# A two-layer graph attention kernel: order of VectorE's reads, of the first unit's weight splits, and of the last unit's contexts

**Trace summary.** How to read it: one execution, slowest core, us unless ns; L and a number is a source line. 1 busy time by engine, 2 the same in 40 slices (tenths; PEclk the granted TensorE clock), 3 DMA queues, 4 the chain that set the end, 5 groups by cost and what they waited for, 6 DMA issues and landing times.

```text
span 2459.0 us, 53382 instructions
## 1 busy us (share of the span) xinstructions
PE 2291.8 (93%) x21568; PEld 1804.1 (73%) x21568; DVE 1802.9 (73%) x3294; ACT 933.1 (38%) x1737; POOL 1022.2 (42%) x1056
## 2 busy tenths in 40 slices
PE   3799999999999999999879999999999999999996
PEld 2677777787777777777656777777777777778774
DVE  7677777777777677777776777776777777777776
ACT  4434333433343333334434333334343333333321
POOL 5734434434434443433644443443443443344320
PEclk8899999999999999999989999999999999999998
DMA  7243444334334433344444445444445544554531
GB/s 218 65 97 82 94 91 104 88 99 95 86 88 105 95 93 97 84 87 109 117 116 123 117 110 123 116 115 101 115 117 125 127 101 103 126 110 117 123 78 58
DMA packets 471190, 259.09 MB, mean 105 GB/s; under 512 B 416416, under 2 KB 420512, under 8 KB 470944
## 3 DMA queue, kind: packets, MB, share of 16 engines
q1 hardware_dynamic: 470944, 255.68, 42.8%
HBM read 104.60 MB, written 50.33 MB: 63 GB/s over the span
## 4 chain that ended last, share of the span: by engine, by line
PE 53%; DVE 27%; issue 7%; DMA 4%; ACT 4%; POOL 3%; SPq 2%; DVEq 0%; ACTq 0%; POOLq 0%
PE ps_a L1312 6%; PE ps_a L1316 6%; PE ps_a L1314 6%; PE ps_a L1326 3%; DVE m_lo L970 3%; PE ps_a L1330 3%; PE ps_a L1328 3%; DVE c_bn L1076 3%; PE ps_b L1312 2%; PE ps_b L1316 2%; PE ps_b L1314 2%; DVE z L1109 2%; DMA hop<-ring 2%; DVE z L1096 2%; PE ps_s L1427 2%
## 5 line engine op out<-in xcount | busy, mean ns | idle before, releaser
L531 POOL TENSOR_TENSOR ring<-xr,ring 128x384 f16<-128x384 f32 x496 | 484.2, 989 | 666.6 <-ACT ring L700 666.4
L1312 PE MATMUL ps_a<-hop,w_hi 128*128 128x256 f16 x2304 | 636.0, 276 | 51.4 <-DVE w_lo L903 21.6
L1314 PE MATMUL ps_a<-hop,w_hi 128*128 128x256 f16 x2304 | 635.7, 276 | 0.0
L1316 PE MATMUL ps_a<-hop,w_lo 128*128 128x256 f16 x2304 | 635.4, 276 | 0.0
L970 DVE TENSOR_TENSOR m_lo<-stage,m_hi 128x512 f16<-128x512 f32 x288 | 247.0, 858 | 163.7 <-ACT m_hi L741 163.7
L741 ACT ACTIVATE m_hi<-stage 128x512 f16<-128x512 f32 x288 | 180.7, 628 | 427.9 <-DVE stage L961 267.4
L1312 PE MATMUL ps_b<-hop,w_hi 128*128 128x256 f16 x1152 | 314.0, 273 | 0.0
L1314 PE MATMUL ps_b<-hop,w_hi 128*128 128x256 f16 x1152 | 314.0, 273 | 0.0
L1316 PE MATMUL ps_b<-hop,w_lo 128*128 128x256 f16 x1152 | 314.0, 273 | 0.0
L1312 PEld LDWEIGHTS ps_a<-hop,w_hi 128*128 128x128 f16 x2304 | 228.1, 99 | 96.5 <-issue 33.8
L700 ACT ACTIVATE ring<-xr 128x384 f16<-128x384 f32 x499 | 252.3, 512 | 95.3 <-DMA hop<-ring 94.9
(11 more groups left out here) (173 smaller groups left out, 5168.8 us busy)
## 6 DMA issues: line engine op xcount, KB each, us to landing
h_rows<-z SPq DMA_DIRECT2D x64, 384.0 KB, 3.1
xr<-h_rows SPq DMA_DIRECT2D x64, 384.0 KB, 3.8
res<-x_rows SPq DMA_DIRECT2D x64, 384.0 KB, 4.4
out<-z SPq DMA_DIRECT2D x64, 384.0 KB, 3.0
xr<-x_rows SPq DMA_DIRECT2D x62, 384.0 KB, 3.9
mask<-adj_rows SPq DMA_DIRECT2D x32, 256.0 KB, 2.7
hop<-ring SPq DMA_TRANSPOSE x501, 2.8
res<-w_chunks SPq DMA_DIRECT2D x12, 384.0 KB, 4.9
```

The lines of the kernel that those rows point to most:

```text
L531: nc.gpsimd.tensor_tensor(to[:, 1, :], piece_at(pair_rows(r), i), to[:, 0, :], ALU.subtract).then_inc(s_lo, 1)
L1312: nc.tensor.matmul(to, w_hi[:, w, k, at], h[:, k, :], start=(fresh and oo == 0 and k == 0), stop=False, skip_group_check=True)
L1314: nc.tensor.matmul(to, w_hi[:, w, k, at], h[:, HK + k, :], start=False, stop=False, skip_group_check=True)
L1316: ins = nc.tensor.matmul(to, w_lo[:, w, k, at], h[:, k, :], start=False, stop=(k == HK - 1), skip_group_check=True)
```

**Timings so far.**

| | before |
|---|---|
| median of 3 runs | 2462.93 us (2460.07 to 2464.01) |
| profiled execution, its own time | 2460.78 us |
| its span | 2459.0 us |
| TensorE (PE) busy | 2291.8 us, 93% |
| VectorE (DVE) busy | 1802.9 us, 73% |
| ScalarE (ACT) busy | 933.1 us, 38% |
| GpSimd (POOL) busy | 1022.2 us, 42% |
| mean granted TensorE clock | 0.981 |

**Task.**

```python
h = jnp.maximum(_layernorm(x, axis=-1), 0.0)
for l in range(2):
    m_left  = einsum('bsh,oh->bso', h, W_left[l])
    m_right = einsum('bsh,oh->bso', h, W_right[l])
    u_left  = einsum('bih,bjh->bij', h, m_left) / temper
    u_right = einsum('bih,bjh->bij', h, m_right) / temper
    u = u_left * adj_tri + u_left * diag_mask + u_right * swapaxes(adj_tri, 1, 2)
    e = exp(u) * adj
    attention = e / (sum(e, axis=2, keepdims=True) + 1e-10)
    h_lin = einsum('bsh,oh->bso', h, W_lin[l]) + b_lin[l]
    h = relu(layer_norm(matmul(attention, h_lin), ln_a[l], ln_b[l]))   # std with ddof=1, eps 1e-3
x = x + h
```

**Patch.**

`v_u4`, VectorE's read of product 5 of v's first job, moves from behind `shifted` to between `masked` and `shifted`. In unit 0 the half chunks are put into other slots. The last operand pieces of the first two pairs (S4) get a buffer of their own in `blin_bc`, whose load moves behind their transposes, and ScalarE's wait for the transposes of S3 goes. In the last unit, attention comes before `v_u4`, contexts 0 and 1 before products 3 and 4 of v, and their statistics among v's last combinations; the residual rows of the last two tiles get buffers of their own.

```diff
-        bc_flat = [a_bc[:].bitcast(F16), b_bc[:].bitcast(F16)]
+        bc_flat = [a_bc[:].bitcast(F16), b_bc[:].bitcast(F16), blin_bc[:].bitcast(F16)]
...
         first_ring += [ring[:, 0], ring[:, 1], ring[:, 2], pieces_of(mask_flat.bitcast(F16)[:, 0:H]),
-                       ring[:, 0], ring[:, 1]]
+                       pieces_of(bc_flat[2][:, 0:H]), pieces_of(bc_flat[2][:, H:2 * H])]
...
-            0: {0: (2, 0), 1: (3, 0), 2: (2, 1), 3: (3, 1), 7: (4, 0), 8: (5, 0), 9: (4, 1), 10: (5, 1),
-                13: (6, 0), 14: (7, 0), 16: (6, 1), 17: (7, 1), 18: (8, 0), 20: (8, 1)},
+            0: {0: (2, 0), 3: (3, 0), 6: (2, 1), 7: (3, 1), 8: (4, 0), 10: (5, 0), 12: (4, 1), 13: (5, 1),
+                15: (6, 0), 16: (7, 0), 17: (6, 1), 18: (7, 1), 19: (8, 0), 21: (8, 1)},
...
+        def context_banks(n, i):
+            if not is_unit(n, UNITS - 1) or i in (0, 2):
+                return [ps_c[:, h, 0:HALF] for h in range(2)]
+            if i == 1:
+                return [ps_s[:].rearrange("p g r -> p (g r)")[:, 0:HALF], ps_d[:, 0:HALF]]
+            return [ps_a[:, 0, 0:HALF], ps_b[:, 0, 0:HALF]]
+
+        def rows_of(n, i):
+            return xr[:, i % 2, :] if is_unit(n, UNITS - 1) and i >= 2 else z[:, i % 2, :]
+
+        def res_of(n, i):
+            if is_unit(n, UNITS - 1) and i >= 2:
+                return last_res[:, (i - 2) * H:(i - 1) * H]
+            return res[:, i % 2, :]
...
                 if first:
-                    for i in (A21, A22):
+                    for i in (S4, A21, A22):
                         sp.wait_ge(s_op[i], 32)
+                    sp.dma_start(blin_bc[:], b_lin[0:1, :].broadcast_to([P, H])).then_inc(s_blin, 16)
...
-            sp.dma_start(blin_bc[:], b_lin[0:1, :].broadcast_to([P, H])).then_inc(s_blin, 16)
...
             def h_hi(r, i):
                 first = r < 2
                 if first:
-                    if i == S4:
-
-                        act.wait_ge(s_op[S3], 32)
+                    pass
...
                 masked(n)
+                v_u4(n, par, 0)
                 shifted(n)
                 chunk(26)
-                v_u4(n, par, 0)
                 v_c22(n, par, 0)
...
             n, par = UNITS - 1, 1
+            attention(n)
             v_u4(n, par, 1)
             v_c22(n, par, 1)
-            attention(n)
+            c_stats(n, 0)
             v_low(n, 1, 22)
+            c_center(n, 0)
             v_c12(n, par, 1)
+            c_stats(n, 1)
             v_low(n, 1, 12)
             v_c21(n, par, 1)
+            c_center(n, 1)
             v_low(n, 1, 21)
-            for i in range(4):
-                c_stats(n, i, last_banks(i))
-                c_center(n, i, last_banks(i))
-                c_affine(n, i)
-                c_final(n, 1, i)
+            c_affine(n, 0)
+            c_final(n, 1, 0)
+            c_affine(n, 1)
+            c_stats(n, 2)
+            c_center(n, 2)
+            c_final(n, 1, 1)
+            c_stats(n, 3)
+            c_center(n, 3)
+            c_affine(n, 2)
+            c_final(n, 1, 2)
+            c_affine(n, 3)
+            c_final(n, 1, 3)
...
             n, par = UNITS - 1, 1
+            pe.wait_ge(s_z1, 4 * n)
+            context(n, 0)
+            pe.wait_ge(s_um, n + 1)
+            pe.wait_ge(s_v11, 2 * n + 2)
+            context(n, 1)
             v_p3(n, par, 1)
             v_p4(n, par, 1)
-            pe.wait_ge(s_z1, 4 * n)
-            context(n, 0, last_banks(0))
-            pe.wait_ge(s_v12, 2 * n + 2)
-            context(n, 1, last_banks(1))
-            pe.wait_ge(s_v21, 2 * n + 2)
-            context(n, 2, last_banks(2))
             pe.wait_ge(s_z1, 4 * n + 1)
-            context(n, 3, last_banks(3))
+            context(n, 2)
+            pe.wait_ge(s_v12, 2 * n + 1)
+            pe.wait_ge(s_v21, 2 * n + 1)
+            context(n, 3)
```

More of the change, by code:

```diff
@@ L106, in raw_of @@
             return t.rearrange("p (s k c) -> p s k c", s=2, k=K)
+        last_res = hops[0][:].rearrange("p o k r -> p (o k r)").bitcast(F32)
         hop_flat = hops[1][:].rearrange("p o k r -> p (o k r)").bitcast(F32)
@@ L207, in build @@
         s_res_in = [sem(f"res_in{t}") for t in range(2)]
+        s_last_res = [sem(f"last_res_in{t}") for t in range(2)]
         s_out = [sem(f"rows_stored{t}") for t in range(2)]
@@ L313, in m_part @@
             return t.rearrange("p (g r) -> p g r", r=S)
-        def last_banks(i):
-            return (ps_c, ps_a, ps_b, ps_c)[i]
+        def context_banks(n, i):
[10 more added lines that the diff above has]
+            return res[:, i % 2, :]
         block = ctx.enter_context(nc.Block())
@@ L370, in load_res @@
                     sp.wait_ge(s_w_lo, w_count(16, 3))
-                wait(sp, s_final, c - 1)
-                sp.dma_start(res[:, i % 2, :], x[bass.ds((n - NGROUP) * ROWS + TILES[i] * P, P), :]
-                             ).then_inc(s_res_in[i % 2], 16)
+                if is_unit(n, UNITS - 1) and i >= 2:
+                    sp.wait_ge(s_p[4], 5 * n)
+                else:
+                    wait(sp, s_final, c - 1)
+                sp.dma_start(res_of(n, i), x[bass.ds((n - NGROUP) * ROWS + TILES[i] * P, P), :]
+                             ).then_inc((s_last_res if is_unit(n, UNITS - 1) and i >= 2 else s_res_in)[i % 2], 16)
             def store(n, layer, i):
@@ L381, in store @@
                 dst = out if layer else h1
-                sp.dma_start(dst[bass.ds((n - layer * NGROUP) * ROWS + TILES[i] * P, P), :], z[:, i % 2, :]
+                sp.dma_start(dst[bass.ds((n - layer * NGROUP) * ROWS + TILES[i] * P, P), :], rows_of(n, i)
                              ).then_inc(s_out[i % 2], 16)
@@ L483, in _ @@
             all_units(unit)
[L484 to L491, removed]
+            for i in range(4):
+                load_res(UNITS - 1, i)
+            for i in range(4):
+                store(UNITS - 1, 1, i)
             for i in range(2):
@@ L595, in unit @@
                     c_pow(n - 1, 2)
-                for slot in (11, 12, 13):
+                for slot in (10, 11, 12, 13):
                     chunk(slot)
@@ L605, in unit @@
                     c_pow(n - 1, 3)
-                for slot in (16, 17):
+                for slot in (15, 16, 17):
                     chunk(slot)
@@ L686, in h_hi @@
                 if first:
-                    if i == S4:
-                        act.wait_ge(s_op[S3], 32)
+                    pass
                 elif r == 2 and i < RING:
-                    act.wait_ge(s_op[(S4, S4, S1)[i]], 32)
+                    act.wait_ge(s_op[(S3, S3, S1)[i]], 32)
                 elif i >= RING:
@@ L1070, in attention, with c_stats @@
                                             ALU.subtract).then_inc(s_att_lo, 1)
-            def c_stats(n, i, banks):
+            def c_stats(n, i):
                 c = 4 * n + i
@@ L1075, in c_stats @@
                 for h in range(2):
-                    nc.vector.bn_stats(c_bn[:, i % 2, h, :], banks[:, h, 0:HALF]).then_inc(s_c_bn, 1)
+                    nc.vector.bn_stats(c_bn[:, i % 2, h, :], context_banks(n, i)[h]).then_inc(s_c_bn, 1)
                 dve.wait_ge(s_c_bn, 2 * c + 2)
@@ L1080, in c_stats, with c_center @@
                                   ).then_inc(s_c_mv, 1)
-            def c_center(n, i, banks):
+            def c_center(n, i):
                 c = 4 * n + i
-                rows = z[:, i % 2, :].rearrange("p (a f) -> p a f", a=2)
+                rows = rows_of(n, i)
                 if n in (0, NGROUP) and i == 0:
                     dve.wait_ge(s_ab, 32 if n == 0 else 64)
-                if i >= 2:
+                if is_unit(n, UNITS - 1) and i >= 2:
+                    dve.wait_ge(s_lo, 16 * UNITS)
+                elif i >= 2:
                     dve.wait_ge(s_out[i % 2], 32 * n + 16)
@@ L1095, in c_center @@
                 dve.wait_ge(s_c_mv, c + 1)
-                nc.vector.scalar_tensor_tensor(rows, banks[:, :, 0:HALF], c_mv[:, i, 0:1],
-                                               a_bc[:].rearrange("p (a f) -> p a f", a=2), ALU.subtract, ALU.mult
-                                               ).then_inc(s_z1, 1)
+                if is_unit(n, UNITS - 1) and i % 2:
+                    at = slice(0, HALF)
+                    nc.vector.scalar_tensor_tensor(rows[:, at], context_banks(n, i)[0], c_mv[:, i, 0:1], a_bc[:, at],
+                                                   ALU.subtract, ALU.mult)
+                    at = slice(HALF, H)
+                    nc.vector.scalar_tensor_tensor(rows[:, at], context_banks(n, i)[1], c_mv[:, i, 0:1], a_bc[:, at],
+                                                   ALU.subtract, ALU.mult).then_inc(s_z1, 1)
+                else:
+                    nc.vector.scalar_tensor_tensor(rows.rearrange("p (a f) -> p a f", a=2), ps_c[:, :, 0:HALF],
+                                                   c_mv[:, i, 0:1], a_bc[:].rearrange("p (a f) -> p a f", a=2),
```

(32 more changed lines are left out.)

**Forecast.** The prediction took TensorE, busy 93% of the span, to set the pace behind the first unit, and VectorE to bound the last. It summed 17 + 4 + 7 = 28 us, 2462.93 - 28 = 2435 us, range 2423 to 2446 us.

**Outcome.** New time over old: 0.9947, so faster.

The change made the kernel 0.5% faster: 2450.04 us median (2445.26 to 2452.29) against 2462.93 us (2460.07 to 2464.01), five runs each, ratio 0.9947 with a 95% interval of 0.9935 to 0.9958. That is 12.9 us, less than half of the 28 us forecast. The profiled execution has a span of 2448.3 us.

What follows compares the result with a forecast made beforehand.

Steps and rivals of the forecast that it cites:

- that of the first unit: First unit: part of TensorE's stops for ScalarE's stage copies saved, most met again later; 7 us gain, the least certain term.
- The step that failed: First unit: TensorE waits 11.8 and 9.1 us for stage copies, ScalarE being held by high parts of chunks 2, 3.
- The rival that was named: First unit: respread delays GpSimd's sums of chunks 5 to 8, stalling about 30 us longer, 2472 us; chance of slower 0.02.
- The steady units: Every unit, v's first job: earlier read of product 5 shortens TensorE's 33 waits; 17 of 21 us back.
- The last unit: Last unit, VectorE the bound: attention fills 2.37 us idle, early statistics fill two 0.59 us gaps; 4 us gain.
- The ring buffer: First unit: ScalarE's 3.85 us stand for a transpose out of the ring buffer goes; counted within the 7 us.

**Why the prediction was wrong.**

**The main cause.** The sign of one term was wrong, that of the first unit. Spreading its weight splits over other slots was counted as part of a gain of 7 us; it cost 12.8 us. With the old table put back into the otherwise unchanged new kernel it took 2437.2 us (2435.0 to 2440.9) instead of 2450.0 us. In the profiled executions the masked product of unit 0 began 10.6 us later than before with the new table and 2.1 us earlier with the old one. The masked product is VectorE's first use of a unit's finished scores.

**The step that failed.** The prediction took TensorE's long stops for ScalarE's first and second stage copy (11.8 and 9.1 us) as due to the high parts of chunks 2 and 3, the weight blocks that are split in unit 0, and counted on some relief. For the first that was a wrong reading: before, the copy came at 39.05 us because ScalarE had stood 6.46 us for transposes out of the ring buffer. With the new buffer and the old table it came at 32.30 us, and TensorE's stop for it was gone, though 7.4 us of a stop for a low part came in its place. For the second the reading was right, and the new table moved that copy from 50.23 to 40.33 us. But nothing was won: the third copy stood at 58.71 us, against 58.21 us with the old table, since in both it comes behind the relu of the next rows, whose scales GpSimd computes behind the masking of a tile whose load ends only at 54 to 55 us. TensorE stopped 12.7 us for it instead of 8.7 us for the second and 2.2 us for the third, and the halves that used to be split in ScalarE's idle time before the relu were now still to do behind it.

A half chunk is not work that fits any gap: it is a link from ScalarE (high part) to VectorE (low part) to GpSimd (sums) back to ScalarE, and in its new slot links stood behind something that waited for something else. The cost by parts:

- *Chunks 2 and 3, 3.1 to 5.7 us.* Putting them back alone took the kernel from 2450.0 to 2447.0 us; with 4 to 8 near their old places they made 5.7 us. ScalarE idled 15.95 us before the relu in the changed kernel and 5.55 us with the old table; their second halves stood behind it.
- *Chunks 4 to 8, 7.2 to 9.8 us.* Putting them back near their old places took the kernel from 2450.0 to 2442.9 us; with chunks 2 and 3 at their old places they made 9.8 us. One part was followed along the chain. VectorE reached the low parts of chunk 8's first half only behind the statistics of rows that were still loading, at 113.17 us; GpSimd idled 9.29 us for them, and since GpSimd computes the next rows' scales behind these sums, ScalarE's relu began at 119.35 instead of 108.79 us (4.3 of these 10.6 us had been lost before: the low part of m that VectorE does a few steps earlier began at 105.09 against 100.83 us). Moving just these low parts ahead on VectorE gave back 5.1 us in the changed kernel and 4.5 us beside the old places of chunks 2 and 3, of which 1.5 and 3.1 us show by the masked product of unit 0.
- *How the 9.8 us divide between chunks 6 to 8 and chunks 4 and 5* stays open: by the times 8.1 and 1.7 us, by the masked product of unit 0 4.9 and 5.0 us, from one profiled execution each.

An engine that takes its work strictly in order cannot pass what waits in front. The Trainium skill says that these do (PSUM — Partial Sum Buffer, Engine vs sequencer instructions: the queues of ScalarE, VectorE and GpSimd are strict first in, first out). The trace agrees: only at 60.65 us did ScalarE take up a split whose input GpSimd had finished at 42.9 us, though it stood idle until 56.86 us.

**The rival that was named.** The prediction's way to a slower kernel was that GpSimd's sums of chunks 5 to 8 would stand behind the next pair's pieces, with 30 us. A loss in the second and third jobs was the right thing to fear, but the mechanism and the price were not. With the sums of chunk 5 moved ahead of those pieces the kernel took 2448.1 us, 2.0 us less and within the spread of the runs. Beside the old places of chunks 2 and 3 the trace shows why: ScalarE then waited 6.09 us for a row sum instead. Of the orders tried, VectorE's for chunk 8 gave back the most. The whole of the loss was less than half of the 30 us. Both the gain of 7 us and the loss of 30 us were stated without following one chunk along its chain.

**The steady units: right, a little small.** The read of product 5 ahead of the shifted sums was counted at 17 us. Alone in the kernel before it gave 21.7 us (2440.6 us, ratio 0.9915, interval 0.9900 to 0.9930), as much as all the 21.3 us of waits that it was to remove. The prediction held back 4 us for waits that would open behind it. In the changed kernel 18.9 us were won from unit 0 to unit 31, 0.61 us a unit; from unit 8 on, where the first unit no longer plays in, it was 15.5 us in 23 units, 0.67 us each. The waits for VectorE's low part before the scores, summed over 150 to 2400 us, grew from 51.3 us there to 55.7 us over 150 to 2390 us.

**The last unit: right, too large.** 4 us were counted. From the start of the last masked product to the end of the span it took 43.30 us before and 40.88 us after, 2.4 us less. The idle of 2.37 us before the read went as expected. But the contexts now stood ahead of TensorE's last products, and there TensorE waited 2.2 us for the attention's low part (2.0 us before, behind the products), and VectorE idled 1.24 us for one of these products and 0.50 us for the first context.

**The ring buffer: right in kind, smaller.** ScalarE's stop for transposes went, which was 6.46 us and not the 3.85 us of the one transpose that the prediction named, and GpSimd's sums of chunk 2 began 3.8 us earlier. At the first masked product 2.1 us of that were left with the old table, of which the kernel with the read alone, which keeps the old buffer, shows 0.4 us as well.

By runs the change is 21.7 us from the read, 3.4 us from the new buffer and the last unit together, less 12.8 us for the table, 12.3 us in all; 12.9 us were measured. This is no test of the parts, since the 3.4 and the 12.8 us are themselves differences along this row of kernels; that the parts come to the whole follows from how they were formed. Without the table the forecast of 2435 us would have been met to 2 us, partly by luck, as the first unit's 7 us were counted and about 2 us came. How the clock and the waits share the cost of the table stays open.

**What to carry to other kernels.**

When work of several engines is moved to another slot, follow one piece of it along its whole chain and ask in each engine's queue what now stands ahead of it and what that waits for; here a load, and scales from another engine, ahead of it cost more than the busy time of what was moved. A gap that a slot seems to fill is often the wait of an instruction that will still stand in front. When a change has parts in different stages, put a time on each stage by one event that every version has: here a gain of 22 us hid a loss of 13 us.

**What the runs showed of the hardware.**

In the first unit TensorE's stops go together with a lower granted clock behind them, so that a stop costs more than its length. Granted clock and TensorE's work in stretches of 10 us (columns: stretch, us, busy time and instructions of PE, PEld, DVE, ACT and POOL, granted clock, DMA share, GB/s), first the changed kernel:

```profile
100.00:110.00 10.00, 4.16 (x56) 3.73 (x57) 7.07 (x8) 4.79 (x9) 4.70 (x4) 0.73 0.43 114
110.00:120.00 10.00, 7.84 (x44) 5.08 (x43) 4.92 (x16) 1.64 (x3) 5.22 (x6) 0.76 0.02 6
120.00:130.00 10.00, 5.99 (x42) 3.77 (x40) 6.80 (x10) 6.57 (x12) 4.49 (x5) 1.00 0.26 50
```

then the same with the old table:

```profile
100.00:110.00 10.00, 8.42 (x94) 7.03 (x95) 7.00 (x19) 6.06 (x10) 5.63 (x6) 0.83 0.42 112
110.00:120.00 10.00, 8.74 (x101) 6.21 (x99) 6.68 (x11) 4.52 (x9) 6.51 (x7) 1.00 0.40 79
```

After the stretch in which TensorE was busy for 4.16 of 10 us, the next was granted 0.76 and got 44 matmuls done in 7.84 us of busy time; with 8.42 us of work ahead it was granted 1.00. The forms of the matmuls differ between the stretches, so the counts are no measure of the clock alone. A matmul of one form is: in the changed kernel, 128x256 with `w_lo` took 421 ns at 50 to 60 us, after the stop of 12.7 us, where 0.50 was granted (1.2 GHz), and 272 ns at 120 to 130 us, where 1.00 was granted (2.4 GHz). The Trainium skill (TensorE: Matmul & The Clock Gate, The HAM clock gate) says that the clock goes by how busy the engine has been and stands at one of two levels, 1.2 or 2.4 GHz; the values between them here are means over 10 us, and the order of the stretches agrees with it.
